# A decoder layer with routed experts: gating spread over the iterations, scattering inside the last cross attention, three experts turned one iteration earlier

### Which function is being tuned?

```python
x = x + self_attention(layernorm(x))            # 16 heads of 32, causal
x = x + cross_attention(layernorm(x), context)  # 16 heads of 32
h = layernorm(x)
gates = softmax(h @ gate_w.T + gate_b)          # 8 experts
top_gates, top_idx = top_k(gates, 2)
expert_out = einsum('bsh,eoh->bseo', h, expert_w) + expert_b
x = x + (take(expert_out, top_idx) * top_gates).sum(2)
```

### What does the change do?

- Early tiles are now 11 (1,400 tokens, the last tile short), each normalised and gated in the full iteration after its rows are stored: one tile per iteration at most. The normalised tile goes to DRAM (`xn_scratch`) and is loaded again for the scatter. Late tiles are two of 100 tokens, the last two batch elements.
- Routing of the early tiles stands in iteration 14 (in four stages), placing in iteration 15, and the 22 scatters of GpSimd in iteration 15, between its cross attention's steps.
- Experts 0 to 2 are loaded into the home of their own halves and turned in iteration 14; experts 3 to 7 in iteration 15.
- The slot tiles (29 now) stand in the steps of iteration 16, with the last element's end of cross attention and the late tiles' gating between them. Slot tiles are loaded into another buffer (`c_raw`), ahead of the stores in the queue. All 16 dense products come after the slots.

```diff
-EARLY = 10
-ROUTE_STEP = 15
-LATE = TT - EARLY
-SLOT_TILES = 2 * EARLY + E - 1
-DENSE_FIRST = 2
+EARLY = 11
+EARLY_ROWS = B * L - 2 * L
+LATE = 2
+TILES = EARLY + LATE
+SLOT_TILES = (2 * EARLY_ROWS + E * (P - 1)) // P
+def turn(t):
+    return (sum(tile_rows(t)) - 1) // L + 2
+GATE_EXTRA = {11: ["FS10"], 12: ["FN10"], 14: ["FX10"], 15: ["FL10"], 16: ["RT00", "RE0"], 17: ["RT01"], 18: ["RT02"],
+              19: ["RT03", "RP"]}
+LAST_STEPS = [
+    ["low3a", "A0", "max_A0", "low3b"],
+    ["B0", "max_B0"],
+    ["MX0", "PV3", "FR"],
...
+    ["MX1", "SC1", "FW30", "FW31", "FW32", "FW33"],
+    ["T1a", "exp1a", "PV0", "SC2"],
+    ["T1b", "exp1b", "high1a", "FW40", "FW41", "FW42", "FW43"],
...
+    ["T3a", "exp3a", "PV2", "SC7"],
+    ["T3b", "exp3b", "high3a", "high3b", "SC8", "SC9", "SC10"],
+]
+END_EXTRA = {2: ["PV3", "scale_heads"], 5: ["TT"], 6: ["TP"], 9: ["FS12"], 10: ["FN12"], 11: ["FX12"], 12: ["FL12"],
+             13: ["RT10", "RE1"], 14: ["RT11"], 15: ["RT12"], 16: ["RT13"]}
+END_STEPS = [["low3a", "low3b", "ST0", "ST1"]] + [
+    ([f"ST{j + 2}"] if j + 2 < SLOT_TILES else []) + [f"SM{j}"] + END_EXTRA.get(j + 1, []) for j in range(SLOT_TILES)]
+def steps_of(n):
...
+    for t in range(EARLY - 1):
+        if turn(t) == n:
+            for h, name in ((2, "FS"), (3, "FN"), (5, "FX"), (7, "FL")):
+                every[h].append(f"{name}{t}")
+    if n == B - 2:
+        for e, h in enumerate((9, 13, 18)):
+            every[h] += [f"FW{e}{k}" for k in range(KD)]
...
+        raw_home = (None, None, None, "c", "T", "v", "T", "v")
...
+            in_place = kind == "FW" and raw_home[int(name[2])] is None
+            act.wait_ge(chunk_ready, it.done(name[:3] + str(KD - 1) if in_place else name))
...
-                  for k, v in (("slots", prob[:].rearrange("p i n -> p (i n)")),
+                  for k, v in (("slots", c_flat),
...
+            turned = [t for t in range(EARLY - 1) if turn(t) == n]
+            for t in turned:
+                load_y(sp, t)
+            if n == B - 2:
+                sp.wait_ge(chunk_out, it.done("SV"))
+                for e in range(3):
+                    load_expert(sp, e)
...
+        def end_loads(sp, it):
+            all_scattered(sp)
+            sp.wait_ge(chunk_out, its[B - 1].done("FW33"))
+            for j in range(4):
+                load_slots(sp, j)
+            for j in range(SLOT_TILES):
+                if j + 4 < SLOT_TILES:
+                    sp.wait_ge(chunk_out, it.done(f"ST{j}"))
+                    load_slots(sp, j + 4)
+                if j >= 2:
+                    store_slots(sp, j - 2)
...
         def pool_scatter(pool, t):
+            n = tile_rows(t)[1]
             if t == 0:
                 pool.wait_ge(placed, 1)
-                pool.wait_ge(slots_zeroed, 16)
+            pool.wait_ge(again_loaded[t % 4], 16 * (t // 4 + 1))
             for i in range(2):
-                pool.indirect_dma_start(xs_dram[:, :], bass.IndirectOffsetOnAxis(ap=slot_i[:, i, t:t + 1], axis=0),
-                                        y_norm[t], None).then_inc(scattered, 16)
+                pool.indirect_dma_start(xs_dram[:, :], bass.IndirectOffsetOnAxis(ap=slot_i[0:n, i, t:t + 1], axis=0),
+                                        y_again[t][0:n], None).then_inc(scattered[t % 4], 16)
```

More of the change, by code:

```diff
@@ new lines, with tile_rows, moved @@
+EARLY_ROWS = B * L - 2 * L
+LATE = 2
+TILES = EARLY + LATE
+SLOT_TILES = (2 * EARLY_ROWS + E * (P - 1)) // P
+SLOTS = SLOT_TILES * P
+def tile_rows(t):
+    if t < EARLY:
+        return t * P, min(P, EARLY_ROWS - t * P)
+    return EARLY_ROWS + (t - EARLY) * L, L
+def turn(t):
+    return (sum(tile_rows(t)) - 1) // L + 2
+def moved(steps, name, to):
+    return [[c for c in step if c != name] + ([name] if h == to else []) for h, step in enumerate(steps)]
+GATE_EXTRA = {11: ["FS10"], 12: ["FN10"], 14: ["FX10"], 15: ["FL10"], 16: ["RT00", "RE0"], 17: ["RT01"], 18: ["RT02"],
+              19: ["RT03", "RP"]}
@@ new lines @@
+LAST_STEPS = [
+    ["low3a", "A0", "max_A0", "low3b"],
+    ["B0", "max_B0"],
+    ["MX0", "PV3", "FR"],
+    ["T0a", "exp0a", "scale_heads"],
+    ["T0b", "exp0b", "SC0", "high0a", "TT"],
+    ["A1", "max_A1", "low0a", "high0b"],
+    ["B1", "max_B1", "low0b", "TP"],
+    ["MX1", "SC1", "FW30", "FW31", "FW32", "FW33"],
+    ["T1a", "exp1a", "PV0", "SC2"],
+    ["T1b", "exp1b", "high1a", "FW40", "FW41", "FW42", "FW43"],
+    ["A2", "max_A2", "low1a", "high1b"],
+    ["B2", "max_B2", "low1b", "FS11", "SC3"],
+    ["MX2", "FW50", "FW51", "FW52", "FW53", "FN11"],
+    ["T2a", "exp2a", "PV1", "SC4"],
+    ["T2b", "exp2b", "high2a", "FX11"],
+    ["A3", "max_A3", "low2a", "high2b", "FL11", "FW60", "FW61", "FW62", "FW63"],
+    ["B3", "max_B3", "low2b", "SC5"],
+    ["MX3", "SC6", "FW70", "FW71", "FW72", "FW73"],
+    ["T3a", "exp3a", "PV2", "SC7"],
+    ["T3b", "exp3b", "high3a", "high3b", "SC8", "SC9", "SC10"],
+]
@@ new lines @@
+END_EXTRA = {2: ["PV3", "scale_heads"], 5: ["TT"], 6: ["TP"], 9: ["FS12"], 10: ["FN12"], 11: ["FX12"], 12: ["FL12"],
[3 more added lines that the diff above has]
+def steps_of(n):
+    if n == B - 1:
+        return LAST_STEPS
+    if n == B:
+        return END_STEPS
+    every = [list(step) for step in (moved(STEPS, "TP", 7) if n == B - 2 else STEPS)]
+    for t in range(EARLY - 1):
[5 more added lines that the diff above has]
+            every[h] += [f"FW{e}{k}" for k in range(KD)]
+    extra = GATE_EXTRA if n == B - 2 else {2: ["FG0"], 7: ["BV0", "BV1"]} if n < 0 else {}
+    for h, names in extra.items():
+        every[h] += names
+    return every
@@ L119 @@
+    [f"ST{j}" for j in range(SLOT_TILES)])
+FFN_KINDS = ("FS", "FN", "FX", "FL", "FG", "FW", "FR", "RT", "RE", "RP", "SC", "ST", "SM", "BV")
 class Iteration:
@@ L124, in __init__ @@
         self.cross, self.prep, self.tail = 0 <= n < B, n < B - 1, n >= 1
[L125 to L127 removed]
+        self.steps = [[c for c in step if c[:2] in FFN_KINDS or self._has(c)] for step in steps_of(n)]
         self.order = [c for step in self.steps for c in step if is_chunk(c)]
@@ L283, in build_layer @@
         late_space = arena[:, 2 * KD * LCP:4 * KD * LCP]
[L284 to L287, removed]
         y_kept = sb("y_kept", [P, 4, D])
[L289 to L295, removed]
+        early_T = y_kept[:, 2].bitcast(F16).rearrange("p (s k t) -> p s k t", s=2, k=KD)
+        late_T = [r.rearrange("p (s k t) -> p s k t", s=2, k=KD)
+                  for r in (split_qk[:].rearrange("p a k l -> p (a k l)")[:, 0:2 * KD * L], late_space[:, 0:2 * KD * L])]
+        xT3 = [early_T if t < EARLY else late_T[t - EARLY] for t in range(TILES)]
+        y = [y_kept[:, t % 2] if t < EARLY else (x_in_all, b_so_all)[t - EARLY][0:L] for t in range(TILES)]
+        y_norm = [y_kept[:, t % 2] if t < EARLY else x_norm[t - EARLY][0:L] for t in range(TILES)]
+        y_again = [y_kept[:, (t + 3) % 4] for t in range(EARLY)]
+        raw_space = {"c": c_flat[:, 0:KD * D], "T": cT[:].rearrange("p k s c -> p (k s c)").bitcast(F32)[:, 0:KD * D],
+                     "v": cv_all[0].bitcast(F32)[:, 0:KD * D]}
+        raw_home = (None, None, None, "c", "T", "v", "T", "v")
+        raw_e = [(bank[:, e * KD * 2 * D:(e + 1) * KD * 2 * D].bitcast(F32) if raw_home[e] is None else
+                  raw_space[raw_home[e]]).rearrange("p (o h) -> p o h", o=KD) for e in range(E)]
+        xn_dram = nc.dram_tensor("xn_scratch", (EARLY * P, D), F32, kind="Internal").ap()
         xs_dram = nc.dram_tensor("xs_scratch", (SLOTS, D), F32, kind="Internal").ap()
@@ L327, in build_layer @@
         expert_i = sb("expert_i", [1, SLOT_TILES], mybir.dt.int32)
[L328 to L333, removed]
+        after_probs = prob[:].rearrange("p i n -> p (i n)")
+        gT_tok = after_probs[0:E, 0:TILES * P].rearrange("e (t p) -> e t p", t=TILES)
+        e_bias = after_probs[0:E, TILES * P:TILES * P + D]
+        g_loaded, e_bias_loaded, gates_zeroed = sem("g_loaded"), sem("e_bias_loaded"), sem("gates_zeroed")
+        y_loaded = [sem(f"y_loaded{t}") for t in range(TILES)]
+        y_stored = sem("y_stored")
+        again_loaded = [sem(f"again_loaded{i}") for i in range(4)]
+        e_loaded = [sem(f"e_loaded{e}") for e in range(E)]
         f_bn, f_stats, f_half, f_rstd, f_norm = (sem(n) for n in ("f_bn", "f_stats", "f_half", "f_rstd", "f_norm"))
@@ L359, in load_expert, with x2_rows, store_y, load_again @@
         def load_expert(sp, e):
-            odd = e % 2
-            sp.dma_start(raw_e[odd], eW[e].rearrange("(o p) h -> p o h", p=P)).then_inc(e_loaded[odd], 16)
+            sp.dma_start(raw_e[e], eW[e].rearrange("(o p) h -> p o h", p=P)).then_inc(e_loaded[e], 16)
+        def x2_rows(t):
+            at, n = tile_rows(t)
+            return x2_dram.rearrange("b l d -> (b l) d")[at:at + n]
         def load_y(sp, t):
[L365 to L374, removed]
+            at, n = tile_rows(t)
+            sp.wait_ge(x2_stored, 16 * ((at + n - 1) // L + 1))
+            if t == 0:
```

(206 more changed lines are left out.)

188 lines of the change are left out of this document (64 added, 124 removed).

### What did one profiled run look like?

How to read it: one execution, slowest core, us unless ns; L and a number is a source line. 1 busy time by engine, 2 the same in 40 slices (tenths; PEclk the granted TensorE clock), 3 DMA queues, 4 the chain that set the end, 5 groups by cost and what they waited for, 6 DMA issues and landing times.

```text
span 1344.0 us, 43383 instructions
## 1 busy us (share of the span) xinstructions
PE 1219.1 (91%) x19183; PEld 805.2 (60%) x19183; DVE 835.3 (62%) x1458; ACT 642.9 (48%) x942; POOL 725.3 (54%) x686
## 2 busy tenths in 40 slices
PE   4789899999999999999999999999997844688898
PEld 4456667675767667676757676766765642344433
DVE  4657576777767686767776776768575863311155
ACT  4236465646555554656465555555564632032300
POOL 1436566575757666665757575766665616200041
PEclk8799999999999999999999999999998866699999
DMA  8010601101010101010010101010103334234364
GB/s 288 1 41 2 252 9 42 39 11 47 3 48 2 48 2 48 9 42 24 26 41 9 47 3 48 2 48 4 47 9 112 104 109 158 71 110 141 126 204 145
DMA packets 43429, 84.74 MB, mean 63 GB/s; under 512 B 3293, under 2 KB 14869, under 8 KB 43245
## 3 DMA queue, kind: packets, MB, share of 16 engines
q1 hardware_dynamic: 40044, 71.48, 16.3%
q0 software_dynamic: 3200, 10.49, 2.3%
HBM read 56.00 MB, written 25.95 MB: 61 GB/s over the span
## 4 chain that ended last, share of the span: by engine, by line
PE 82%; DMA 4%; DVE 4%; POOL 3%; issue 3%; ACT 2%; SPq 1%; ACTq 0%; DVEq 0%; POOLq 0%
PE psum L273 53%; PE psum L832 7%; PE psum L930 6%; PE psum L915 5%; DMA prob<-xs_scratch 3%; PE psum L850 2%; PE psum L809 2%; PE psum L801 1%; POOL xs_scratch L638 1%; DMA bank<-in_L_attn_Wv 1%; PE psum L456 1%; DVE c_most L1158 1%; PE psum L765 1%; PE psum L817 1%; DVE xT L1073 1%
## 5 line engine op out<-in xcount | busy, mean ns | idle before, releaser
L1336 POOL TENSOR_TENSOR bank<-prob,bank 128x1200 f16<-128x1200 f32 x128 | 314.9, 2470 | 206.7 <-ACT bank L1019 206.7
L1158 DVE TENSOR_REDUCE c_most<-psum 100x4 f32<-100x1444 f32 x128 | 211.5, 1653 | 20.8 <-PE psum L915 18.7
L273 PE MATMUL psum<-bank,cT 128*128 128x512 f16 (+1 forms) x864 | 198.6, 379 | 0.0
L273 PE MATMUL psum<-cT,bank 128*128 128x361 f16 x1152 | 195.9, 321 | 0.0
L1010 ACT ACTIVATE prob<-psum 128x1200 f32<-128x1200 f32 x128 | 150.0, 1172 | 60.6 <-PE psum L930 56.4
L1019 ACT ACTIVATE bank<-prob 128x1200 f16<-128x1200 f32 x128 | 151.6, 1197 | 1.5
L273 PEld LDWEIGHTS psum<-cT,bank 128*128 128x128 f16 x1152 | 105.9, 99 | 65.1 <-issue 3.5
L273 PEld LDWEIGHTS psum<-bank,cT 128*128 128x128 f16 (+1 forms) x864 | 85.2, 101 | 88.0 <-issue 4.1
L1001 ACT ACTIVATE cv<-psum 128x512 f16<-128x512 f32 x96 | 57.4, 598 | 153.5 <-PE psum L273 151.9
L1126 DVE SCALAR_TENSOR_TENSOR bank<-psum,b_part,bank 128x361 f16<-128x361 f32 x128 | 74.4, 591 | 86.7 <-ACT bank L991 86.7
L991 ACT ACTIVATE bank<-psum,b_part 128x361 f16<-128x361 f32 x128 | 72.1, 563 | 108.6 <-PE psum L273 108.6
(11 more groups left out here) (225 smaller groups left out, 2009.6 us busy)
## 6 DMA issues: line engine op xcount, KB each, us to landing
c_raw<-in_ctx SPq DMA_DIRECT2D x16, 960.0 KB
xs_scratch<-y_kept SPq DMA_DIRECT2D x1, 6912.0 KB, 21.6
prob<-xs_scratch SPq DMA_DIRECT2D x27, 256.0 KB, 2.8
ys_scratch<-bank SPq DMA_DIRECT2D x27, 256.0 KB, 2.0
cT<-in_L_ffn_expert_w SPq DMA_DIRECT2D x4, 1024.0 KB, 5.4
cv<-in_L_ffn_expert_w SPq DMA_DIRECT2D x4, 1024.0 KB, 5.5
x_in<-in_x SPq DMA_DIRECT2D x16, 200.0 KB
x_scratch<-x_out SPq DMA_DIRECT2D x16, 200.0 KB
```

The source lines that it names most:

```text
L273: last = pe.matmul(out_ap, a(pa), b(pb), start=(i == 0 and j == 0), stop=(i == len(pairs) - 1 and j == 2))
L1158: dve.tensor_reduce(c_most[:, hf], score[0:L, :, 0:HC], AXIS.X, ALU.max).then_inc(max_done, 1)
L1336: pool.tensor_tensor(prob16[o % 2][:, (2 + part) * PT:(3 + part) * PT], prob[:, part], prob16[o % 2][:, part * PT:(part + 1) * PT], ALU.su ...
```

### How long did it take before?

| | us |
|---|---|
| median of 3 runs | 1348.55 (1347.22 to 1349.49) |
| the profiled execution: its time | 1345.71 |
| its span in the trace | 1344.0 |
| TensorE busy (PE) | 1219.1, 91% |
| VectorE busy (DVE) | 835.3, 62% |
| ScalarE busy (ACT) | 642.9, 48% |
| GpSimd busy (POOL) | 725.3, 54% |

### What happened to the run time?

Run time went down by 4.1%.

| | before | after |
|---|---|---|
| median, us | 1347.88 (1345.78 to 1349.49) | 1292.77 (1292.04 to 1294.45) |
| span of the profiled execution | 1344.0 | 1290.9 |
| TensorE busy | 1219.1 (91%) | 1195.0 (93%) |

The ratio is 0.9594 (0.9577 to 0.9611): 55.1 us faster, where 38 were forecast.

A forecast was written before the change was run, and what follows sets the result against it. TensorE was taken to bound the full iterations, a chain from engine to engine the last one. Terms 29 - 21 - 44 + 2 - 4 = -38 us gave 1310 us, range 1293 to 1329.

The forecast's parts named there:

- Slot loop: Slot tiles and their products: 27 took 3.67 us each; 3.5 us for each of 29, 101 us, so +2 us.
- the 13 idle microseconds: TensorE's idle time within the 99 us that 27 slot tiles took in the kernel before.
- The stretch before the slots: After the last iteration: 59 us holding 20 scatters, which move into that iteration; 15 us remain, so -44 us.
- 6 us for the last element's end: Between last scores and slot products: some 6 us of last attention and second gating, part of the 15 us left.
- Last iteration: Nine gate tiles, ten expert blocks and the routing leave it; the attention's chain remains, 67 us for 88, so -21 us.
- Full iterations: Gating for eleven tiles and twelve expert blocks added at full cost, 22 us, plus 7 us of waits: +29 us.
- End: After the slots: two dense products at 2.69 us leave, the gates' turns enter: -4 us.
- The strongest way to the other side: Full iterations: gating makes an in-order engine wait, some 4 us in each of eleven, giving 1354 us; chance of slower 0.06.

### Why was the prediction right in direction and too small?

The main cause of the measured gain is that the stretch between the last cross attention's scores and the first slot product shrank from 66.55 us to 9.0, more than the 53.1 us by which the whole span shrank. With the 22 scatters and seven of the reloads that feed them put back behind the scores, this stretch was 47.5 us and the kernel took 1317.7 us instead of 1292.8. So hiding the scatters under the cross attention took 38.5 us out of the stretch, and 24.9 us off the kernel, since the last iteration became longer. The other 19 us of the stretch are mostly the late gating and the dense products, which left it; this is by subtraction and no run separates them. The second cause is the slot loop's queue: with each slot tile's store put back ahead of the loads, the kernel was 20.1 us slower. Put back one at a time, the two cost 45.0 of the 55.1 us; no run put back both, and none parts the other 10. The forecast named the first cause; it gave 38 us in all where 55.1 were measured, and the measured 1292.77 us lies 0.2 below the low end of its range. Five terms:

- **Slot loop, forecast +2 us: failed, in its sign.** It took 3.5 us for each of 29 tiles and set 6 us of other work beside them; measured, the loop's step is 3.19 us with that other work inside, so the loop became 9.2 us shorter. TensorE is busy in all of it. With the stores put back ahead of the loads, the step was 3.86 us: so the old step, 3.78 us in the same order, was long because loads stood behind a store that was waiting. The forecast took only a part of the 13 idle microseconds as recoverable; all of them went. With the stores ahead, TensorE was also busy 4.5 us longer in the loop (93.7 us against 89.2): where a turn had waited for its load, its product started 0.91 us after the turn's start, elsewhere 0.44 us.
- **The stretch before the slots, forecast -44: right in its cause, too small.** The forecast's 9 us from the last scores to the first slot product were measured as 9.0, from the end of the last exponential to the copy of that product. Its old length was read as 59 us, from rough borders, where the two events stand 66.55 us apart; and 6 us for the last element's end were charged here, although they turned up inside the slot loop. Measured: -57.5. Both terms together: -42 forecast, -66.7 measured.
- **Last iteration, forecast -21: failed.** It was set at 67 us from borders where it had been 88; between equal events it went from 81.8 to 75.3, so -6.5. With the scatters out of it, it took 61.3 us, 20.5 less than before: the forecast fits an iteration without scatters. The step that failed is that it put nothing down for the scatters there and gave no reason. They cost 14.0 us inside, 8 of them one hold-up of TensorE.
- **Full iterations, forecast +29: too dear.** Measured +19.5. A gated tile (one whose gates are computed in that iteration) lengthened its iteration by 0.74 us (62.36 against 61.62) in seven of nine iterations and by 1.60 and 1.34 in the last two of them, not 1.19 in each. The prices had been read in the last iteration at a granted clock of 0.79; the full iterations ran at 1.00. These nine tiles should then cost 8.1 us up to iteration 14, but the two kernels reach it only 3.9 us apart, since the old kernel's iterations from the seventh on ran 61.8 to 62.7 us without any gating; why they did, and why the last two gated ones were longer, is not known. Of the 15.6 us in the last full iteration, 7.4 are the three experts: with them moved to the last iteration, which became 2.5 us longer, the kernel took 1287.3 us, 5.4 less. So this part of the change seems to cost time, though the intervals of the two ratios to the kernel before overlap a little (0.9544 to 0.9590 with the experts moved, 0.9577 to 0.9611 without).
- **End, forecast -4: failed, but small.** Measured +0.6. Two dense products left it, but the sums of the gathered parts, a series of 13 steps, now start 12.2 us after the last slot copy (1225.0 to 1237.2), behind four dense products and the gates' turns. They had started 2.5 us after it (1278.7 to 1281.2), behind one dense product, and five dense products ran behind the series or in its last step; now none is left behind it.

The strongest way to the other side, 4 us of waiting in each gated iteration beyond the work itself, did not come: the whole price of a tile was 0.74 us in seven iterations and at most 1.60 in the other two ahead of the last full one.

### What carries over to other kernels?

Work of an idle engine that stands alone between two stages is worth moving under a stage bound by others; but charge the host stage, under which it is moved, for it. Here a series of scatters of 28 us took 38.5 us out of the stretch and made the host stage 14.0 us longer. In a ring of buffers fed by one in-order queue, put the load that someone will wait for ahead of the store that waits itself: one such order was worth 20 us on 29 tiles. And compare two traces at the same events, not at borders read off by eye: two old lengths of this forecast were off by 6 to 8 us for that alone (88 us against 81.8, 59 against 66.55).

### What did the runs show of the hardware?

While the scatters of the last tiles ran in the new kernel, TensorE's products came in bursts that started 0.7 to 2.1 us apart, with no wait that the profile knows: one group of 48 took 8.8 us, and 0.7 us with all the scatters put back behind the scores. With only the last eight of them put back, and the reloads left in, the hold-up was gone too. In the ten microseconds from 1112 us, the queue of the scatters (software_dynamic) held 60.3% of the 16 DMA engines and the instruction queue moved a single packet:

```profile
q0 software_dynamic: 654, 2.09, 60.3%
q1 hardware_dynamic: 135, 0.25, 9.2%
q8 instruction: 1, 0.02, 0.6%
```

With three experts' turns moved into the last iteration, the hold-up stayed but fell mostly on the next 48 products, which took 8.9 us. So it goes with the scatters and not with a certain instruction. That late instructions are the cause would fit the bursts, but no run separates it from another effect of the scatters on TensorE; and the one packet on the instruction queue took about 1 us (0.6% of 16 engines' 10 us), no longer than one that came with the scatters put back (1.3 us, 2.0% of 16 engines' 4 us); how long a fetch waits before its packet starts is not in the profile. The Trainium skill, "Runtime: NRT & Kernel Launch", section "Instruction fetch mechanics", says that engines stream their instructions in blocks of 16 KiB over a DMA queue of their own, at a cost that is mostly hidden. The blocks agree (154 packets, 2.52 MB, 16.4 KB each); whether the cost stayed hidden in this stretch no run here shows.
